# Second layer norm of a two-layer kernel on one core, with its turnings, copies and first projections, in two halves of four chunks

## The chip, the core and the metric

One core of a Trainium2 chip runs the whole program: two layers, each with a token mixer (attention, then a gated delta rule) and a mixture of experts. The metric is the device time of one execution in microseconds (us), lower is better, given as the median of several runs. The engines are named as in the profile: PE is TensorE (its weight loads are PEld), DVE VectorE, ACT ScalarE, POOL GpSimd, SP the engine that issues most of the DMAs.

## The reference, cut to what matters

```
x = L0_attn_x                                  # 1 x 1024 x 256
xn = _layernorm(x)
x = x + attention(xn) * silu(moe(xn))          # first layer
xn = _layernorm(x)                             # the second layer norm: (x - mean) / sqrt(var + 1e-5)
mixed = xn @ W_qkv;  z = xn @ W_z
beta = sigmoid(xn @ W_b);  a = xn @ W_a        # with the router: the "first projections"
...                                            # causal convolution, gated delta rule, norm, @ W_out
router_logits = xn @ Wr                        # 8 experts, top 2
x = x + s * silu(moe)
```

## The kernel before

The 1024 tokens lie as NC = 8 chunks of 128 tokens (one token in a partition), the 256 features as KT = 2 halves of 128. An `all_engine_barrier` separates the layers. Each engine has its own list of instructions in program order (`block.tensor`, `block.vector`, `block.scalar`, `block.gpsimd`, `block.sync`), and semaphores between them carry every dependence. No scheduler changes that order.

The change touches the first steps behind the barrier, in `stage_l1`:

1. DVE, `dve_layer_norm`: `bn_stats` of the 8 chunks of `x_nat` (L75), `bn_aggr` of each to mean and variance `bn_mv` (L78), then a wait for POOL, then `tensor_scalar` (L83): subtract the mean and multiply by `rstd`, chunk by chunk, into `xn_nat`. Each L75 and each L83 raises `s_l1` by one, so 16 means that the norm is done.
2. POOL, `pool_rsqrt_var`: variance plus epsilon (L89), then the power -1/2 (L90), for all 8 chunks in one instruction each (128x8).
3. PE waits for `s_l1` = 16, then turns `xn_nat` (L1452): 16 transposes of 128x128 into banks 2 to 5 of PSUM, first the 8 chunks of feature half k = 0 (two banks), then those of k = 1.
4. ACT copies each feature half from its two banks to `xnT` (L1711, 128x1024).
5. PE projects the router, beta and a logits (L1459): per chunk two matmuls 128x72, fp32, each of which shows as two records in the trace. Then come the 16 matmuls (32 records) of the first convolution group, `project(0, n)` (L1344), and the units of the mixture of experts: gate (L1418), up (L1428), the token weights (L1437), down (L1445).

DVE goes on behind the norm with L2080 to L2082 (`norm_w_half`, `taps`, from small DMAs), and then waits for the projections at L2020. POOL goes on with `memset` L1877 and six `affine_select` (L98, L100), which make `sel1`. SP issued the DMAs of small inputs and of `w_conv_st` at once behind the barrier. After the mixture of experts a loop (`Fori`) over the NK = 16 key heads takes the rest of the time.

Of the kernel before, what the change touches and what calls it, by code (L numbers as in the profile page):

```python
# [13 lines left out]
ALU = mybir.AluOpType  # L14
# [7 lines left out]
P = 128  # L22
T, D = 1024, 256
NC = T // P
KT = D // P
HALF = 512
# [20 lines left out]
LN_EPS = 1e-5  # L47
# [24 lines left out]
def dve_layer_norm(dve, step, x, st, mv, xn, s_var, s_rstd, rstd):  # L72

    for c in range(NC):
        step(dve.bn_stats(st[:, c, :], x[:, c, :]))  # L75
    step.wait()
    for c in range(NC):
        last = dve.bn_aggr(mv[:, c, :], st[:, c, :])  # L78
    last.then_inc(s_var, 1)
    dve.wait_ge(s_var, 1)  # L80
    dve.wait_ge(s_rstd, 1)
    for c in range(NC):
        step(dve.tensor_scalar(xn[:, c, :], x[:, c, :], mv[:, c, 0:1], rstd[:, c:c + 1],  # L83
                               ALU.subtract, ALU.mult))


def pool_rsqrt_var(nc, pool, step, mv, rstd, minus_half, s_var, s_rstd):
    pool.wait_ge(s_var, 1)
    step.link(nc.gpsimd.tensor_scalar(rstd[:, 0:NC], mv[:, :, 1], LN_EPS, None, ALU.add))  # L89
    nc.gpsimd.tensor_tensor(rstd[:, 0:NC], rstd[:, 0:NC], minus_half[:, 0:1].broadcast_to([P, NC]),  # L90
                            ALU.pow).then_inc(s_rstd, 1)
# [143 lines left out]
def stage_inputs(nc, m, x, w_attn, w_o, gate0, down0):  # L235

    with ExitStack() as ctx:
# [129 lines left out]
        def _(dve):  # L367
            step = Chain(dve, s_dve)
            dve.wait_ge(in_x, 16)
            dve_layer_norm(dve, step, m.x, m.st, m.mv, m.xn, s_var, s_rstd, m.rstd)  # L370
            step.wait()
            for n in range(3):
# [723 lines left out]
def stage_l1(nc, m, router1, w_ba, dt_bias, a_log, norm_w, w_tap, gu1, down1, w_conv, w_z, w_out, out):  # L1096

    with ExitStack() as ctx:
        def sb(name, shape, dt=F32):
            return ctx.enter_context(nc.sbuf_tensor(name, shape, dt))  # L1100

        def sem(name):
            return ctx.enter_context(nc.semaphore(name))

        ps = m.ps
# [38 lines left out]
        st = sb("S", [P, 2, P])  # L1144
# [20 lines left out]
        def floats(buffer, at, size, shape="", dt=F32, **dims):  # L1165
            ap = buffer[:, at:at + size]
            if dt is not F32:
# [32 lines left out]
        s_lnv, s_lnr, s_tr, s_xnT, s_proj = (sem("l1_var"), sem("l1_rstd"), sem("xn_transposed"), sem("xnT_made"),  # L1200
                                             sem("router_made"))
        s_l1, s_pool, s_zero, s_sel = sem("l1_dve_steps"), sem("l1_pool_steps"), sem("w3_zeroed"), sem("sel_made")
# [30 lines left out]
        s_zp, s_tz, s_zs, s_oz, s_var, s_rr, s_og = (sem("z_made"), sem("z_tanh"), sem("z_silu"), sem("oz_made"),  # L1233
                                                     sem("o_var_made"), sem("o_rsqrt_made"), sem("og_made"))
# [19 lines left out]
        def base(lv, e):  # L1254

            return ((4, 0)[e], (4, 0)[e], (4, 1)[e])[lv - FIRST]
# [4 lines left out]
        def two_banks(b):  # L1261
            return ps[:, b:b + 2, :].rearrange("p b n -> p (b n)")
# [71 lines left out]
        def _(pe):  # L1334
# [111 lines left out]
                                   start=i == 0 and c % 2 == 0, stop=i == TILES1 - 1 and c % 2 == 1)  # L1446
                mm.then_inc(s_dn, 1)

            pe.wait_ge(s_l1, 2 * NC)
            for k in range(KT):  # L1450
                for c in range(NC):
                    mm = pe.transpose(ps[:, 2 + 2 * k + c // 4, (c % 4) * P:(c % 4 + 1) * P],  # L1452
                                      m.xn[:, c, k * P:(k + 1) * P], m.ident[:])
                mm.then_inc(s_tr, 1)
            pe.wait_ge(in_r, 32)
            pe.wait_ge(s_xnT, 2)
            for c in range(NC):
                for k in range(KT):
                    mm = pe.matmul(ba_in[:, c // 4, c % 4, :], m.xnT[:, k, c * P:(c + 1) * P], wr[:, k, :],  # L1459
                                   start=k == 0, stop=k == KT - 1)  # L1460
# [3 lines left out]
            for u in range(MOE_UNITS):  # L1464
# [10 lines left out]
                if u == 5:  # L1475
                    pe.wait_ge(s_eg, 3)
                    for n in range(2):
                        mm = pe.transpose(ps[:, 3, NV * NC + n * P:NV * NC + (n + 1) * P],
                                          m.eg[:, 0, 16 * n:16 * n + 16, :].rearrange("p h c -> p (h c)"), m.ident[:])
                    pe.wait_ge(s_gcs, 1)  # L1480
                    for n in range(2):
                        mm = pe.transpose(ps[:, 2, n * P:(n + 1) * P], gc[:, n * P:(n + 1) * P], m.ident[:])
# [13 lines left out]
            with pe.Fori(0, NK) as i:  # L1496
# [9 lines left out]
                for b in range(4):  # L1506
# [4 lines left out]
                    for c in (2 * b, 2 * b + 1):  # L1511
                        mm = pe.matmul(ps[:, 4 + b, (c % 2) * 256:(c % 2 + 1) * 256], cv[:, 1, c * P:(c + 1) * P],
                                       cv[:, 0:2, c * P:(c + 1) * P], start=True, stop=True)
# [17 lines left out]
                for b, (bank, ks) in enumerate(SUB_BANKS):  # L1531
                    pe.wait_ge(s_ya, i * 4 + OUT_BANKS.index(bank) + 2)
                    for k in ks:
                        at, n = sub_columns(k)[1], BLK - 1 - k
                        mm = pe.matmul(ps[:, bank, at:at + UNITS * n], row[:, k, :], uc[:, :, k + 1:], start=True, stop=True)  # L1535
# [9 lines left out]
                for e in range(2):  # L1545
                    pe.wait_ge(s_p0 if e == 0 else s_p1, i + 1)
                    for j in range(NC // 2):
                        mm = pe.transpose(ps[:, 2 + e, j * P:(j + 1) * P], pd[:, e, 2 * j:2 * j + 2, :].rearrange("p c n -> p (c n)"), m.ident[:])
# [4 lines left out]
                for lv in range(FIRST, LEVELS - 1):  # L1553
                    s = 1 << lv
                    n0 = 2 * (lv - FIRST)
                    for e in range(2):
                        if lv > FIRST:
                            pe.wait_ge(s_yt, i * NT + n0 + e - 1)
                        pe.sem_inc(s_passed, 1)
                        for c in range(NC):  # L1560
                            for h in (LO, HI):
                                g, at, bank, slot, _, _ = place(lv, c, h)
                                dst = ps[g, bank + base(lv, e), slot * 32:(slot + 1) * 32].rearrange("p (b s) -> p b s", s=s)
                                mm = pe.matmul(dst, ua[h, e, c, 1, h], qd[h, e, c, :].rearrange("p (b t s) -> p b t s", t=2, s=s)[:, :, 0, :],
                                               start=True, stop=True)
                        mm.then_inc(s_x, 1)
                    for e in range(2):
                        pe.wait_ge(s_xt, i * ND + n0 + e + 1)
                        if lv > FIRST:
                            pe.wait_ge(s_pt, i * ND + n0 + e - 1)  # L1570
                        pe.sem_inc(s_passed, 1)
                        for c in range(NC):
                            for h in (LO, HI):
                                g, at, _, _, bank, slot = place(lv, c, h)
                                mm = pe.matmul(ps[h, bank + base(lv, e), slot * 32:(slot + 1) * 32], pd[g, e, at, :], xs32[g, e, at, :], start=True, stop=True)
                        mm.then_inc(s_y, 1)
                    if lv == FIRST:
                        project(i + 1, 7)
                    for e in range(2):
                        pe.wait_ge(s_yt, i * NT + n0 + e + 1)  # L1580
                        for j in range(NC // 2):
                            mm = pe.transpose(ps[:, 2 + e, j * P:(j + 1) * P], qd[:, e, 2 * j:2 * j + 2, :].rearrange("p c n -> p (c n)"), m.ident[:])
                        mm.then_inc(s_t, 1)

                for e in range(2):
                    pe.wait_ge(s_yt, i * NT + NT + e - 1)
                    pe.sem_inc(s_passed, 1)
                    for c in range(NC):
                        mm = pe.matmul(ps[HI, base(LEVELS - 1, e), c * 64:(c + 1) * 64], ua[LO, e, c, 1, HI], qd[LO, e, c, :], start=True, stop=True)  # L1589
                    mm.then_inc(s_x, 1)  # L1590
                project_z(i, 0)
                for e in range(2):
# [3 lines left out]
                    for c in range(NC):  # L1596
                        mm = pe.matmul(ps[LO, base(LEVELS - 1, e), c * 64:(c + 1) * 64], xs[HI, e, c, :], e_p[HI, e, c, HI], start=True, stop=True)  # L1597
# [6 lines left out]
                for c in range(NC):  # L1604
                    bank = 3 + c % 2
                    if c:
                        for e in range(2):
                            pe.wait_ge(s_S, i * 14 + 2 * c + e - 1)
                            mm = pe.matmul(ps[:, 1, e * P:(e + 1) * P], kqe[:, e, 1, c * P:(c + 1) * P], st[:, e, :], start=True, stop=True)  # L1609
# [14 lines left out]
                    for e in range(2):  # L1624
                        mm = pe.matmul(ps[:, 1, e * P:(e + 1) * P], e_p[:, e, c, :], vnat[:, e, c, :], start=True, stop=True)  # L1625
# [13 lines left out]
                    for e in range(2):  # L1639
                        mm = pe.matmul(ps[:, bank, e * P:(e + 1) * P], ua[:, e, c, 0, :], wsb[:, e, :], start=c == 0, stop=c == 0 or e == 1)  # L1640
# [9 lines left out]
        def _(act):  # L1650
# [55 lines left out]
                nc.scalar.activation(tanh_moe, m.yacc[:, 4 * half:4 * half + 4, :].rearrange("p c d -> p (c d)"), ACT.Tanh, scale=0.5  # L1706
                                     ).then_inc(s_tm, 1)

            for k in range(KT):
                act.wait_ge(s_tr, k + 1)  # L1710
                nc.scalar.copy(m.xnT[:, k, :], two_banks(2 + 2 * k)).then_inc(s_xnT, 1)  # L1711
            act.wait_ge(s_ab, 1)
            nc.scalar.activation(m.beta[:, 0:NV, :], m.beta[:, 0:NV, :], ACT.Exp, scale=-1.0).then_inc(s_eab, 1)
            nc.scalar.activation(ea, sa, ACT.Exp).then_inc(s_eab, 1)
# [37 lines left out]
            with act.Fori(0, NK) as i:  # L1752
# [24 lines left out]
                for e in range(2):  # L1777
                    act.wait_ge(s_qt, i * 2 + e + 1)
                    for h, odd, src in halves(e, 1):
                        last = nc.scalar.copy(qd[h, e, odd::2, :], src)  # L1780
# [3 lines left out]
                for n, (lv, e) in enumerate(DOUBLINGS[:NT]):  # L1784
# [5 lines left out]
                    else:  # L1790
                        for h, odd, src in halves(e):
                            last = nc.scalar.copy(e_p[h, e, odd::2, h], src)
# [26 lines left out]
        def _(pool):  # L1819
# [52 lines left out]
            l1 = Chain(pool, s_pool)  # L1872
            g.memset(raw[:, :, 0:TAPS - 1], 0.0).then_inc(s_init, 1)
            g.memset(w3f.rearrange("p c s -> p (c s)"), 0.0).then_inc(s_zero, 1)
            pool_rsqrt_var(nc, pool, l1, m.mv, m.rstd, m.minus_half, s_lnv, s_lnr)
            pool.wait_ge(s_l1, 2 * NC)
            l1.link(g.memset(sel1, 1.0))  # L1877
            pool_expert_rows(nc, l1, sel1, F1, E1)
# [44 lines left out]
            with pool.Fori(0, NK) as i:  # L1923
# [7 lines left out]
                for e in range(2):  # L1931
                    for half in range(2):
                        of = slice(4 * half, 4 * half + 4)
# [43 lines left out]
        def _(dve):  # L1977
            step = Chain(dve, s_dve)
# [96 lines left out]

            l1 = Chain(dve, s_l1)
            beta = m.beta[:, 0:NV, :]
            dve_layer_norm(dve, l1, m.x, m.st, m.mv, m.xn, s_lnv, s_lnr, m.rstd)
            dve.wait_ge(in_w, 64)
            l1.link(dve.tensor_scalar(m.norm_w[:], nw, 0.5, None, ALU.mult))  # L2080
            l1.link(dve.tensor_scalar(m.taps[:, 0:NK + 1], tap_in, 0.5, None, ALU.mult))
# [239 lines left out]
```

## Time and profile before

| | |
|---|---|
| runs shown | 1934.45, 1938.27, 1939.06 us; median 1938.27 |
| profiled execution: its own time | 1930.35 us |
| its span, first to last instruction | 1928.6 us |
| mean granted TensorE clock | 0.974 of full speed |
| busy share of the span | PE 92%, DVE 74%, ACT 51%, POOL 37% |
| second layer norm to last first projection | 529.22 to 546.21 us |

Times inside the profile count from the start of the span. An instruction's record runs from its start to its end. Records of one engine that follow each other overlap a little, since the next starts before the last one has drained. So a row "x8" of a timeline gives the stretch from the first start to the last end, and the mean of one can be longer than the spacing of their starts.

### The profile page before, as it was taken

To read this page: it belongs to the slowest core of one execution; us is meant where nothing else is said; L and a number is where in the kernel's file an instruction comes from. 1 tells how busy PE (TensorE), PEld (TensorE's weight loads), DVE (VectorE), ACT (ScalarE), POOL (GpSimd) and SP (SyncE) were. 2 spreads that over 40 slices of the span, in tenths; PEclk is the share of its full clock that TensorE was granted. 3 is DMA by queue.
4 is the path that set the end of the run, shared out by engine and by line. 5 is a ranking of instruction groups with operands and counts; after the bars stand their busy time and mean duration, and the time that the engine had idled before them with its cause. 6 is when DMAs were issued, how large, how long until landed. Compare 5 with 4: busy or idle time off the path is not lost.

```text
span 1928.6 us, 43598 instructions
## 1 busy us (share of the span) xinstructions
PE 1774.4 (92%) x14838; PEld 1284.5 (67%) x14838; DVE 1421.1 (74%) x2477; ACT 987.0 (51%) x2680; POOL 705.1 (37%) x870
## 2 busy tenths in 40 slices
PE   4578888899889999999999999999999999999997
PEld 3236665333545568777787787787877877877776
DVE  5776775111477578888888888888888888888887
ACT  1002223788522246566666565565665756656664
POOL 5640001120040224263362552643624616426334
PEclk9779998999989999999999999999999999999999
DMA  6725664010022310100100001001001010010010
GB/s 255 227 92 175 191 185 132 26 31 13 1 82 73 96 48 13 44 33 11 44 7 37 33 11 44 33 11 44 33 11 44 0 44 33 11 44 33 11 55 22
DMA packets 76374, 112.43 MB, mean 58 GB/s; under 512 B 24332, under 2 KB 57756, under 8 KB 73122
## 3 DMA queue, kind: packets, MB, share of 16 engines
q1 hardware_dynamic: 72810, 102.95, 16.1%
q0 software_dynamic: 3072, 8.39, 1.4%
q10 hardware_dynamic: 446, 0.48, 0.1%
q8 instruction: 28, 0.46, 0.1%
q14 instruction: 18, 0.15, 0.0%
HBM read 86.22 MB, written 28.73 MB: 60 GB/s over the span
## 4 chain that ended last, share of the span: by engine, by line
PE 55%; ACT 10%; issue 3%; DVE 3%; POOL 1%; DMA 0%; ACTq 0%; SPq 0%; POOLq 0%; DVEq 0%
PE ps L1344 9%; PE ps L1391 6%; PE ps L1401 4%; PE ps L1535 3%; PE ps L1638 3%; PE ps L1625 3%; PE ps L1640 3%; ACT gmask_Q L1780 2%; PE ps L1609 2%; PE ps L1614 2%; PE ps L1418 2%; PE ps L1428 2%; PE ps L1445 2%; PE ps L1597 2%; PE ps L1589 2%
## 5 line engine op out<-in xcount | busy, mean ns | idle before, releaser
L1860 POOL TENSOR_TENSOR kq_decayed<-conv,decay_rows 128x256 f32<-128x256 f32 x234 | 181.7, 801 | 452.2 <-PE ps L1638 452.2
L1989 DVE SCALAR_TENSOR_TENSOR conv<-raw,tap_st,conv 128x1024 f32<-128x1024 f32 x202 | 280.8, 1390 | 3.6
L1344 PE MATMUL ps<-xnT,w_conv_st 128*128 128x512 f32 x544 | 245.9, 596 | 0.0
L817 DVE TENSOR_REDUCE m_part<-ps 128x1 f32<-128x640 f32 (+7 forms) x176 | 176.1, 1027 | 67.8 <-PE ps L668 49.5
L1344 PEld LDWEIGHTS ps<-xnT,w_conv_st 128*128 128x128 f32 x544 | 98.2, 190 | 99.7 <-issue 94.9
L1020 ACT ACTIVATE probs<-ps 128x1024 f32<-128x1024 f32 (+1 forms) x192 | 142.1, 816 | 39.7 <-PE ps L944 17.8
L1401 PE MATMUL ps<-w_z_st,xnT 128*128 128x256 f32 x512 | 150.4, 396 | 0.0
L1659 ACT COPY raw<-ps 128x512 f32<-128x512 f32 x136 | 80.7, 593 | 123.3 <-PE ps L1344 122.5
L912 POOL DMA_INDIRECT slot_outputs<-scratch_slots_y,token_slots x32 | 30.4, 950 | 303.6 <-POOLq L497 207.4
L645 PE MATMUL ps<-k_stack,q_stack 128*128 128x512 bf16 (+3 forms) x384 | 103.3, 363 | 33.4 <-DVE m_part L817 18.1
L1391 PE MATMUL ps<-w_out_st,xn_nat 128*128 128x256 f32 x544 | 125.9, 384 | 6.9 <-ACT xn_nat L1692 6.9
L1954 POOL TENSOR_TENSOR o<-o,silu_z 128x256 f32<-128x256 f32 x128 | 120.8, 959 | 19.6 <-ACT o_squares L1686 19.6
L1773 ACT ACTIVATE v_nat<-ps,norm_k 128x128 f32<-128x128 f32 x256 | 69.9, 393 | 101.8 <-PE ps L1371 101.8
L1046 DVE COPY oT<-ps 128x1024 f32<-128x1024 f32 x8 | 9.8, 1225 | 149.4 <-PE ps L928 149.4
L1391 PEld LDWEIGHTS ps<-w_out_st,xn_nat 128*128 128x128 f32 x544 | 100.5, 190 | 28.3 <-issue 11.6
L1802 ACT COPY W<-ps 128x256 f32<-128x256 f32 x128 | 47.7, 373 | 133.3 <-PE ps L1625 132.0
L941 PE MATMUL ps<-q_stack,k_stack 128*128 (+3 forms) x384 | 92.3, 333 | 18.7 <-ACT probs L1020 15.7
L1934 POOL TENSOR_TENSOR k_nat_decayed<-k_nat,decays 128x512 f32<-128x512 f32 x64 | 96.0, 1530 | 17.2 <-DVEq L2131 16.0
L1998 DVE SCALAR_TENSOR_TENSOR conv<-tanh_conv,conv 128x1024 f32<-128x1024 f32 x67 | 94.4, 1409 | 7.3 <-ACT tanh_conv L1665 7.2
L941 PEld LDWEIGHTS ps<-q_stack,k_stack 128*128 (+1 forms) x384 | 34.0, 98 | 92.2 <-issue 67.8
L2241 DVE SCALAR_TENSOR_TENSOR S<-S,unit_scalars,ps 128x128 f32<-128x128 f32 x192 | 58.1, 344 | 49.0 <-PE ps L1638 47.8
L1945 POOL TENSOR_TENSOR gmask_Q<-a_own,block_mask_of_half 128x512 f32<-128x512 f32 x16 | 24.7, 1544 | 188.9 <-DVE a_own L2174 188.9
(356 smaller groups left out, 4330.1 us busy)
## 6 DMA issues: line engine op xcount, KB each, us to landing
decay_rows<-scratch_egc SPq DMA_DIRECT2D x17, 1024.0 KB, 4.6
w_conv_st<-in_w_conv SPq DMA_DIRECT2D x17, 512.0 KB, 3.2
scratch_slots_x<-yacc SPq DMA_DIRECT2D x8, 1024.0 KB, 15.0
slot_rows<-scratch_slots_x SPq DMA_DIRECT2D x16, 512.0 KB, 4.9
scratch_slots_y<-slot_outputs SPq DMA_DIRECT2D x16, 512.0 KB, 3.7
w_gate_up<-in_gu SPq DMA_DIRECT2D x8, 768.0 KB
w_gate_up<-in_gu SPq DMA_DIRECT2D x32, 192.0 KB
k_nat_decayed<-in_gu SPq DMA_DIRECT2D x22, 256.0 KB, 2.8
```

Source lines behind the costliest of these rows:

```text
L645: return pe.matmul(ps[:, bank, at:at + hi - lo], m.qst[:, REP * i + h, qt * P:(qt + 1) * P], m.kst[:, i, lo:hi], start=first, stop=last)
L817: dve.tensor_reduce(dst, src, AX.X, ALU.max).then_inc(s_max, 1)
L941: mm = pe.matmul(ps[:, bank, 0:w], m.kst[:, bass.ds(i, 1), kt * P:(kt + 1) * P], m.qst[:, bass.ds(i * REP + 2 * pair + q, 1), at:at + w], ...
L1020: nc.scalar.activation(pr[:, kt % 2, 2 * pair:2 * pair + 2, done:done + w], ps[:, 2 * (n % 3):2 * (n % 3) + 2, 0:w], ACT.Exp, scale=SCALE) ...
L1344: mm = pe.matmul(ps[:, 6 + n % 2, :], wc[:, k, (n // 2) * P:(n // 2 + 1) * P], m.xnT[:, k, (n % 2) * HALF:(n % 2 + 1) * HALF], start=k == ...
L1391: mm = pe.matmul(ps[:, OUT_BANKS[n], (c % 2) * D:(c % 2 + 1) * D], oT[:, e, c * P:(c + 1) * P], wo[:, e, :], start=e == 0, stop=e == 1)
L1401: mm = pe.matmul(ps[:, 5, 0:256], m.xnT[:, k, c * P:(c + 1) * P], wz[:, k, :], start=k == 0, stop=k == KT - 1)
L1860: op = g.tensor_tensor(kqe[:, e, :, at], cv[:, 0:2, at], egr[:, e, at].unsqueeze(1).broadcast_to([P, 2, P]), ALU.mult)
L1934: op = g.tensor_tensor(ke[:, e, of], knat[:, of], m.eg[:, 1, bass.ds(2 * i + e, 1), of].rearrange("p h c -> p (h c)") .unsqueeze(2).broadc ...
L1954: g.tensor_tensor(oc, oc, zs[:, c, :], ALU.mult).then_inc(s_oz, 1)
L1989: op = dve.scalar_tensor_tensor(out=cv[:, t, :], in0=raw[:, t, at:at + T], scalar=tap[:, t, at:at + 1], in1=cv[:, t, :], op0=ALU.mult, op1 ...
L1998: dve.scalar_tensor_tensor(out=cv[:, t, :], in0=thc[:], scalar=1.0, in1=cv[:, t, :], op0=ALU.add, op1=ALU.mult).then_inc(s_cvd, 1)
```

## The change

What was done for eight chunks is done for chunks 0 to 3 and then for chunks 4 to 7.

- DVE: statistics and aggregation of the first half, then those of the second, then the four normalisations of the first half, and of the second; each half waits for its own `rstd`.
- POOL: the addition and the power twice, 128x4 each.
- PE: the turnings half by half (within a half, k = 0 then k = 1), behind `s_l1` = 12 and 16. The projections of chunks 0 to 3 wait for two copies, those of chunks 4 to 7 for four.
- ACT: four copies of 128x512 in place of two of 128x1024, in the order of the turnings.

```diff
+def dve_layer_norm_halves(dve, step, x, st, mv, xn, s_var, s_rstd, rstd):
+    for half in range(2):
+        of = range(half * NC // 2, (half + 1) * NC // 2)
+        for c in of:
+            step(dve.bn_stats(st[:, c, :], x[:, c, :]))
+        step.wait()
+        for c in of:
+            last = dve.bn_aggr(mv[:, c, :], st[:, c, :])
+        last.then_inc(s_var, 1)
+    for half in range(2):
+        dve.wait_ge(s_var, half + 1)
+        dve.wait_ge(s_rstd, half + 1)
+        for c in range(half * NC // 2, (half + 1) * NC // 2):
+            step(dve.tensor_scalar(xn[:, c, :], x[:, c, :], mv[:, c, 0:1], rstd[:, c:c + 1],
+                                   ALU.subtract, ALU.mult))
+
+
+def pool_rsqrt_var_halves(nc, pool, step, mv, rstd, minus_half, s_var, s_rstd):
+    for half in range(2):
+        of = slice(half * NC // 2, (half + 1) * NC // 2)
+        pool.wait_ge(s_var, half + 1)
+        step.link(nc.gpsimd.tensor_scalar(rstd[:, of], mv[:, of, 1], LN_EPS, None, ALU.add))
+        nc.gpsimd.tensor_tensor(rstd[:, of], rstd[:, of], minus_half[:, 0:1].broadcast_to([P, NC // 2]),
+                                ALU.pow).then_inc(s_rstd, 1)
...
-            pe.wait_ge(s_l1, 2 * NC)
-            for k in range(KT):
-                for c in range(NC):
-                    mm = pe.transpose(ps[:, 2 + 2 * k + c // 4, (c % 4) * P:(c % 4 + 1) * P],
-                                      m.xn[:, c, k * P:(k + 1) * P], m.ident[:])
-                mm.then_inc(s_tr, 1)
+            for half in range(2):
+                pe.wait_ge(s_l1, NC + (half + 1) * NC // 2)
+                for k in range(KT):
+                    for c in range(half * NC // 2, (half + 1) * NC // 2):
+                        mm = pe.transpose(ps[:, 2 + 2 * k + half, (c % 4) * P:(c % 4 + 1) * P],
+                                          m.xn[:, c, k * P:(k + 1) * P], m.ident[:])
+                    mm.then_inc(s_tr, 1)
             pe.wait_ge(in_r, 32)
-            pe.wait_ge(s_xnT, 2)
             for c in range(NC):
+                if c % 4 == 0:
+                    pe.wait_ge(s_xnT, KT + c // 4 * KT)
                 for k in range(KT):
...
-            for k in range(KT):
-                act.wait_ge(s_tr, k + 1)
-                nc.scalar.copy(m.xnT[:, k, :], two_banks(2 + 2 * k)).then_inc(s_xnT, 1)
+            for half in range(2):
+                for k in range(KT):
+                    act.wait_ge(s_tr, half * KT + k + 1)
+                    nc.scalar.copy(m.xnT[:, k, half * HALF:(half + 1) * HALF], ps[:, 2 + 2 * k + half, :]).then_inc(s_xnT, 1)
```

The names in brackets below are the semaphores that a row waits for: `l1_dve_steps` is `s_l1`, `l1_var` is `s_lnv` (mean and variance made), `l1_rstd` is `s_lnr`, `xnT_made` is `s_xnT`. First DVE, from the barrier to its wait for the projections, before:

```order
L75 BN_STATS bn_st<-x_nat 128x6 x8
L78 BN_AGGR bn_mv<-bn_st 128x2 [waits l1_dve_steps]
L78 BN_AGGR bn_mv<-bn_st 128x2 x7
L83 TENSOR_SCALAR xn_nat<-x_nat,bn_mv,rstd 128x256 [waits l1_rstd,l1_var]
L83 TENSOR_SCALAR xn_nat<-x_nat,bn_mv,rstd 128x256 x7
L2080 TENSOR_SCALAR norm_w_half<-silu_z 128x1 [waits l1_small_in]
```

and DVE of the changed kernel at the same place (its line numbers are its own):

```order
L92 BN_STATS bn_st<-x_nat 128x6 x4
L95 BN_AGGR bn_mv<-bn_st 128x2 [waits l1_dve_steps]
L95 BN_AGGR bn_mv<-bn_st 128x2 x3
L92 BN_STATS bn_st<-x_nat 128x6 x4
L95 BN_AGGR bn_mv<-bn_st 128x2 [waits l1_dve_steps]
L95 BN_AGGR bn_mv<-bn_st 128x2 x3
L101 TENSOR_SCALAR xn_nat<-x_nat,bn_mv,rstd 128x256 [waits l1_rstd,l1_var]
L101 TENSOR_SCALAR xn_nat<-x_nat,bn_mv,rstd 128x256 x3
L101 TENSOR_SCALAR xn_nat<-x_nat,bn_mv,rstd 128x256 [waits l1_rstd,l1_var]
L101 TENSOR_SCALAR xn_nat<-x_nat,bn_mv,rstd 128x256 x3
```

The same instructions on the same data, with the first variances handed to POOL four `bn_stats` earlier, and both halves' statistics ahead of the first normalisation. Then PE, from the turnings (`xn_nat`) over the first projections (into `ps`, weights from `xnT`) to the first convolution group, before:

```order
L1452 MATMUL ps<-ident,xn_nat 128x128 [waits l1_dve_steps]
L1452 MATMUL ps<-ident,xn_nat 128x128 x15
L1459 MATMUL ps<-att_U,xnT 128x72 [waits xnT_made,l1_router_in]
L1459 MATMUL ps<-att_U,xnT 128x72 x15
L1344 MATMUL ps<-xnT,w_conv_st 128x512 [waits w_conv_in]
```

and PE of the changed kernel:

```order
L1480 MATMUL ps<-ident,xn_nat 128x128 [waits l1_dve_steps]
L1480 MATMUL ps<-ident,xn_nat 128x128 x7
L1480 MATMUL ps<-ident,xn_nat 128x128 [waits l1_dve_steps]
L1480 MATMUL ps<-ident,xn_nat 128x128 x7
L1488 MATMUL ps<-att_U,xnT 128x72 [waits xnT_made,l1_router_in]
L1488 MATMUL ps<-att_U,xnT 128x72 x7
L1488 MATMUL ps<-att_U,xnT 128x72 [waits xnT_made]
L1488 MATMUL ps<-att_U,xnT 128x72 x7
L1371 MATMUL ps<-xnT,w_conv_st 128x512 [waits w_conv_in]
```

Each of PE's two waits has become two, of which the first asks for half as much.

## Rows read from the trace of the kernel before

**Rows 1.** The page: busy time, share of the span, instructions.
```profile
PE 1774.4 (92%) x14838; PEld 1284.5 (67%) x14838; DVE 1421.1 (74%) x2477; ACT 987.0 (51%) x2680; POOL 705.1 (37%) x870
```

**Rows 2.** The chain that ended last, in order of time: start us, us, what.
```profile
529.22 2.73 DVE bn_st L75 x8
531.96 0.65 DVE bn_mv L78 x8
533.05 1.70 POOL rstd L90
534.85 2.68 DVE xn_nat L83 x8
537.60 3.67 PE ps L1452 x16
541.29 1.02 ACT xnT L1711
542.45 3.76 PE ps L1459 x32
```

**Rows 3.** The timeline: start us, us, what, count, [idle before <-releaser].
```profile
532.70 0.27 POOL L89 TENSOR_SCALAR rstd<-bn_mv 128x8 f32<-128x8 f32 x1 [2.74 <-DVE bn_mv L78]
537.58 1.28 POOL L1877 MEMSET att_U<- 128x1408 bf16 x1 [2.85 <-DVE norm_w_half L2080]
537.62 1.39 DVE L2081 TENSOR_SCALAR taps<-silu_z 128x272 f32<-128x272 f32 x1
539.05 1.27 DVE L2082 TENSOR_SCALAR taps<-silu_z 128x16 f32<-128x16 f32 x1
```

**Rows 4.** Groups of DVE, 529 to 542 us: count, busy us, mean ns.
```profile
L75 DVE BATCH_NORM_STATS2 bn_st<-x_nat 128x6 f32<-128x256 f32 x8 | 2.7, 416 | 1.2 <-PEq L203 1.2
L83 DVE TENSOR_SCALAR xn_nat<-x_nat,bn_mv,rstd 128x256 f32<-128x256 f32 x8 | 2.7, 414 | 2.2 <-POOL rstd L90 2.2
L78 DVE BATCH_NORM_AGGREGATE bn_mv<-bn_st 128x2 f32<-128x6 f32 x8 | 0.6, 154 | 0.0
```

**Rows 5.** Groups of POOL over the whole span, shapes apart: a power and a multiplication.
```profile
L1854 POOL TENSOR_TENSOR o_rsqrt<-o_rsqrt,minus_half 128x8 f32<-128x8 f32 x32 | 53.3, 1666 | 2.5
L1835 POOL TENSOR_TENSOR rsqrt_k_sq<-rsqrt_k 128x8 f32<-128x8 f32 x17 | 3.5, 203 | 1.3
```

**Rows 6.** DVE beside POOL: timeline of layer 0's norm, of the loop, and L83 overall.
```profile
13.61 3.67 POOL L231 MEMSET q_stack<- 128x4096 bf16 x1
...
716.17 1.54 POOL L1945 TENSOR_TENSOR gmask_Q<-a_own,block_mask_of_half 128x512 f32<-128x512 f32 x1 [21.29 <-DVE a_own L2174]
716.73 1.53 DVE L1987 TENSOR_SCALAR conv<-raw,tap_st 128x1024 f32<-128x1024 f32 x1
...
L83 DVE TENSOR_SCALAR xn_nat<-x_nat,bn_mv,rstd x16: 395/413/3681, 13.1 to 537.1; 128x256 f32<-128x256 f32 x16
```

**Rows 7.** One line's instructions: ns min/median/max, first and last start us.
```profile
L1452 PE MATMUL ps<-ident,xn_nat x16: 421/421/474, 537.6 to 540.8; 128*128 128x128 f32 x16
...
L1459 PE MATMUL ps<-att_U,xnT x32: 275/275/302, 542.4 to 545.9; 128*128 128x72 f32 x32
...
L1027 ACT COPY xnT<-ps x4: 586/586/587, 514.3 to 522.6; 128x512 f32<-128x512 f32 x4
```

**Rows 8.** Stretches: us, busy us (count) of each engine, granted clock, DMA.
```profile
537.50:541.95 4.45, 3.67 (x16) 3.27 (x16) 2.75 (x4) 1.67 (x2) 4.16 (x4) 0.50 1.06 383
541.95:546.10 4.15, 3.65 (x33) 3.69 (x34) 0.00 (x0) 0.35 (x1) 3.94 (x4) 1.00 0.07 21
```

**Rows 9.** DMA issues from 526 us: KB, us from issue to landing; issue of w_conv_st.
```profile
w_conv_st<-in_w_conv SPq DMA_DIRECT2D x1, 512.0 KB, 5.5
...
532.07 0.43 SPq L1291 DMA_DIRECT2D w_conv_st<-in_w_conv  x1
```

**Rows 10.** The timeline of PE at the loop's first pass.
```profile
688.41 3.50 PE L1512 MATMUL ps<-conv 128*128 128x256 f32 x8
...
692.79 1.89 PE L1512 MATMUL ps<-conv 128*128 128x256 f32 x8
```

More of the change, by code:

```diff
@@ L1874, in _ @@
             g.memset(w3f.rearrange("p c s -> p (c s)"), 0.0).then_inc(s_zero, 1)
-            pool_rsqrt_var(nc, pool, l1, m.mv, m.rstd, m.minus_half, s_lnv, s_lnr)
+            pool_rsqrt_var_halves(nc, pool, l1, m.mv, m.rstd, m.minus_half, s_lnv, s_lnr)
             pool.wait_ge(s_l1, 2 * NC)
@@ L2077, in _ @@
             beta = m.beta[:, 0:NV, :]
-            dve_layer_norm(dve, l1, m.x, m.st, m.mv, m.xn, s_lnv, s_lnr, m.rstd)
+            dve_layer_norm_halves(dve, l1, m.x, m.st, m.mv, m.xn, s_lnv, s_lnr, m.rstd)
             dve.wait_ge(in_w, 64)
```

## The prediction

> **What bounds the kernel now.** I read the page first: PE is busy for 92% of the span [rows 1], so only what keeps PE waiting, or slows it, can be won. Then the chain of waits in order of time, around the place of the change [rows 2]: from 529.22 to 537.53 us no step of the chain is PE's. The steps are DVE's statistics, its aggregation, POOL's power, DVE's eight normalisations. Then come PE's 16 turnings (3.67 us), ACT's second copy (1.02 us), and the first projections, which end at 542.45 + 3.76 = 546.21 us. The whole stretch from the barrier to there is 17.0 us, and everything behind it in the program waits for it. After that the chain is PE's own: convolution matmuls and the mixture of experts. The stretches [rows 8] show a second thing: the turnings ran at half of the clock (granted 0.50, the 1.2 GHz level), and full clock (2.4 GHz) was back from 541.95 us on, just before the projections. From the first turning to that moment passed 541.95 - 537.58 = 4.37 us.
>
> Everything behind 546.21 us I take to move as one piece. The experts' units and the loop hang on PE's semaphores in program order; the weights' DMAs of the later units are released by PE too. The gain is then the time by which the first convolution matmul starts earlier. What could hold it back is what does not hang on PE: `w_conv_st` was issued at 532.07 and takes 5.5 us to land [rows 9], so is there at 537.6 us, some 5 us before it is wanted. POOL's `sel1` follows the norm and is wanted only in the first unit of the experts, behind all 32 records of the convolution. DVE's L2081 and L2082 took to 540.32 us [rows 3], both stretched by POOL, and they start when the norm ends; even if the small DMAs that they wait for landed only at 537.6, they still end before the new end of the projections. In those three places the cost is nothing.
>
> **The change part by part.** The sum runs on the clock of the profiled execution.
>
> *DVE and POOL, first half.* Statistics follow each other every (2.73 - 0.42) / 7 = 0.33 us, aggregations every (0.65 - 0.15) / 7 = 0.07 [rows 2, 4]. Four statistics: 3 x 0.33 + 0.42 = 1.40; the drain to the first aggregation 0.03; four of these 3 x 0.07 + 0.15 = 0.36. The first variances are made at 529.22 + 1.79 = 531.01 instead of 532.61. POOL's addition followed 0.09 us behind that, the power 0.35 us behind the addition [rows 2, 3]. So the first power starts at 531.45. The second drain costs DVE 0.1 us, and the second variances are made at 532.76.
>
> *The power for four columns* is in no row. For eight it is 1.67 us, in all 32 instances of the loop; a multiplication of the same shape, on the same engine, takes 0.20 [rows 5]. Lower bound 0.20, upper bound 1.68. As the two rows differ by 1.46 us with eight columns and the operation is the only difference, I let that part go with the columns: 0.20 + 0.73 = 0.93 us. The first power ends at 532.38, while DVE is still at its second statistics: hidden. DVE can begin the first normalisation at 532.76.
>
> *DVE beside POOL.* This is where the new order costs something. Before, DVE was idle while POOL made the power. Now POOL's second addition (532.85) and second power (533.20 to 534.13) fall beside the first normalisations. Do the two engines work side by side? The rows say no for this kind of instruction. In layer 0 the same L83 took 3.68 us instead of 0.41 beside a memset of POOL of 3.67 us; in the loop a `tensor_scalar` of DVE lasted until 0.55 us behind the end of POOL's multiplication; L2081 ended 0.15 us behind the end of POOL's memset [rows 3, 6]. So a normalisation that meets POOL's instruction ends about 0.15 us behind it. Step by step, normalisations follow each other every (2.68 - 0.41) / 7 = 0.32 us: number 1 begins at 532.76 and ends at 533.26 behind the addition; number 2 begins at 533.17 and ends at 534.28 behind the power; numbers 3 and 4 begin at 534.19 and 534.51. The first half is done at 534.92, the second at 534.83 + 3 x 0.32 + 0.41 = 536.20 (before: 537.53). Without this blocking, half one would be done at 532.76 + 1.37 = 534.13; it costs 0.8 us. The statistics beside POOL's first power are not slowed: L75 averaged 416 ns [rows 4] with a POOL memset beside the first ones, and their spacing is even.
>
> The Trainium skill bears on this (page "SBUF — State Buffer", section "Who interferes with whom"): VectorE and GpSimd share a pair of SBUF ports; a VectorE instruction in a two-port mode (it names `tensor_scalar`) and one of GpSimd exclude each other, and whoever issues first holds the pair for the whole instruction. By the rule as by rows 6 the power would block the normalisations, and the sum is 3.6 us below; if it did not hold for a power, it is 4.4 us (B). This is a rule that speaks against overlapping those two steps, and rows 3 and 6 agree with it.
>
> *PE.* The first turning comes 0.05 us behind the first half, at 534.97. Turnings at half clock follow each other every (540.8 - 537.6) / 15 = 0.216 us [rows 7]. Eight take 1.73 us, to 536.70, when the second half (536.20) is there: no gap. All 16 take 3.46. The projections' first weights are turned long since (two copies of 0.59 us behind the first eight turnings), so they follow at once: 534.97 + 3.46 = 538.43, against 542.45 before. That is 4.0 us. The copy which used to stand between, and the 0.15 us behind it, are gone from the path; the fourth copy ends about 0.8 us behind the last turning, and the first 16 records of the projections take 16 x 0.112 = 1.8 us, so it is hidden. Cost of the two further copies (4 x 0.59 against 2 x 1.01): nothing, the same cover.
>
> *The clock.* Before, the projections ran wholly at full clock, 0.112 us apart [rows 7, 8]. Now they begin 3.46 us behind the first turning. If full clock is back 4.37 us behind the first turning again, at 539.34, 0.9 us of them run at half clock, which costs 0.45 us.
>
> Sum: 4.0 - 0.45 = 3.6 us, and the profiled execution would give 1930.35 - 3.6 = 1926.8 us. It lies 7.9 us below the median of the runs shown, so the median goes to 1938.27 - 3.6 = **1934.7 us**, 0.19% less. A measurement of this kernel tells no change from one of up to about 0.3%, or 5.8 us, so this is "within".
>
> **The rivals.**
>
> A. *The power does not shrink* (1.68 us for four columns): the first ends at 533.13, the second runs from about 533.47 to 535.15 and holds normalisation 1 or 2 up. The first half is done near 535.95, the first turning at 536.01, the projections begin at 539.47: 3.0 - 0.45 = 2.5 us. For it: POOL's powers all read 1.67 and none is smaller. Against it: the large step from multiplication to power, which must be work on elements. Median 1935.8.
>
> B. *The power does not hold DVE up*: first turning 534.18, projections from 537.64, 4.8 - 0.45 = 4.4 us; median 1933.9. For it: in the loop no power stood beside such an instruction of DVE, so the trace has no instance. Against it: a memset, a multiplication of POOL and the rest of [rows 3, 6] all held DVE up.
>
> C. *The clock returns no earlier than before* (541.95 us): the projections run at half speed for 3.5 us and lose 1.75; gain 2.3, with A 1.7. For it: its moment hangs on more than the first turning, and I have one instance. Median 1936.0.
>
> D. *Something behind eats it*, so that the result is within 1 us of before: a wait that does not move with PE. Nearest is the loop's first pass, where a dip of the clock stretched four matmuls to 3.50 us from 1.89 [rows 10]; it may fall otherwise, by up to 1.6 us either way. Median 1938.
>
> E. *Slower*: half clock persists. The place is the projections and the convolution matmuls behind them. The 4.0 us are used up if it lasts 8 us from 538.43, to about 546.5; beyond, each us costs another half, and 0.3% slower needs it until 558 us, for a median of 1944. Against it: the clock came back with PE busy for 3.67 of 4.45 us and idle at the end [rows 8], while the turnings and the projections now join without a gap.
>
> **How the numbers follow.** Forecast 0.55, A 0.15, B 0.10, C 0.11, D 0.05, E 0.02, and 0.02 for a gain beyond all of these. A to D and the forecast end within 0.3% by themselves. But runs of one kernel lay 4.6 us apart, 0.24%, and the profiled one lower still; so a true 0.1% to 0.2% may be measured as more than 0.3%. I give 0.15 of the chance to faster, 0.80 to within, 0.05 to slower. Known costs put the median between 1933.4 (B with a return of the clock in time) and 1937; the spread of the runs adds some 4 us below and 2 above: 1929.5 to 1938.8.
>
> **What would show it.** In the profile after: the four-column power at 0.93 us, or at 1.67 for A; one of the first four normalisations over 1 us long, its end 0.15 us behind the second power; the first turning near 535.0; the turnings without a gap; the first projection 3.5 us behind the first turning and its records closer together after the clock's return; the first convolution matmul near 542.6, and the same distance from there to the end as before (to within 1.6 us). The prediction is wrong if that distance changes by more, or if PE waits again for the second half or for `w_conv_st`.

## The result and the profile after

The changed kernel took 1927.49 us in the median (6 runs, 1923.87 to 1932.14), the kernel before 1936.26 (6 runs, 1933.76 to 1939.06). The ratio is 0.9954, 95% interval 0.9941 to 0.9966: 0.46% or 8.8 us faster, where I had forecast 3.6 us and a change within 0.3%. The time lies below my range.

The profiled execution of the changed kernel tells another story. It is the slowest of its six (1932.14 us), with a span of 1930.4 us against 1928.6 us before. The timeline of its stage, from the barrier on (start us, us, what, count, [idle before <-releaser]):

```profile
530.58 1.41 DVE L92 BATCH_NORM_STATS2 bn_st<-x_nat 128x6 f32<-128x256 f32 x4 [1.23 <-PEq L230]
532.84 1.06 POOL L110 TENSOR_TENSOR rstd<-rstd,minus_half 128x4 f32<-128x4 f32 x1
534.02 1.36 DVE L101 TENSOR_SCALAR xn_nat<-x_nat,bn_mv,rstd 128x256 f32<-128x256 f32 x4
534.20 0.31 POOL L109 TENSOR_SCALAR rstd<-bn_mv 128x4 f32<-128x4 f32 x1 [0.30 <-DVE bn_mv L95]
534.59 1.04 POOL L110 TENSOR_TENSOR rstd<-rstd,minus_half 128x4 f32<-128x4 f32 x1
535.44 3.71 PE L1480 MATMUL ps<-ident,xn_nat 128*128 128x128 f32 x16 [8.07 <-DVE xn_nat L101]
535.75 1.38 DVE L101 TENSOR_SCALAR xn_nat<-x_nat,bn_mv,rstd 128x256 f32<-128x256 f32 x4 [0.36 <-POOL rstd L110]
538.95 6.94 PE L1488 MATMUL ps<-att_U,xnT 128*128 128x72 f32 x32
545.68 1.15 PE L1371 MATMUL ps<-xnT,w_conv_st 128*128 128x512 f32 x1
```

Counted from the first statistics, as everything below is, the turnings start at 4.86 us (before: 537.58 - 529.22 = 8.36, [rows 2, 3]) and the projections at 8.37 (13.23). The first half's four normalisations took 1.36 us, beside a POOL addition and the first 0.8 us of a power: nothing stretched them. But the projections took 6.94 us where [rows 2] has 3.76. The stretches of this execution show why (columns as in [rows 8]):

```profile
535.40:538.90 3.50, 3.46 (x16) 3.29 (x17) 2.71 (x7) 1.74 (x3) 1.87 (x3) 0.50 0.90 296
538.90:545.60 6.70, 6.70 (x34) 6.70 (x33) 1.02 (x1) 0.61 (x2) 6.40 (x5) 0.50 0.72 257
545.60:548.20 2.60, 2.60 (x5) 1.19 (x5) 1.95 (x6) 0.83 (x3) 2.40 (x2) 0.50 0.00 0
548.20:552.20 4.00, 4.00 (x11) 1.76 (x10) 2.20 (x10) 1.34 (x4) 3.94 (x7) 1.00 0.00 0
```

PE was busy without a gap from 535.44 us on and still ran at half clock (1.2 GHz) until 548.2 us, 12.8 us later, through all the turnings, all the projections and 2.5 us of convolution. So the 4.9 us by which the projections started earlier were 0.5 us when the experts' first matmul began (30.15 us, before 30.61). This is not rival C, which had full clock back at 541.95 us, but the mechanism of rival E: half clock through the projections and into the convolution, 9.3 us from the first projection on, where E had 8 us use the gain up. The mean clock of this execution was 0.971, that of the other five 0.976 to 0.979, so those were probably different. I made two theories of it. Theory 1: the schedule gives 4 to 5 us, and when full clock returns in this stage differs from execution to execution, with better odds in the new order. Theory 2: the schedule's 4 to 5 us are all, the rest is the spread of the runs.

### The profile page after: what moved, and what is told of

It is laid out like the page before. It is cut to its first block, busy times and chain, and to the rows that moved or that the text cites. A ratio compares the mean times of both kernels' runs of the same rounds, so it can differ in the third digit from the quotient of the medians.

```text
span 1930.4 us, 43603 instructions
## 1 busy us (share of the span) xinstructions
PE 1778.4 (92%) x14838; PEld 1286.0 (67%) x14838; DVE 1420.2 (74%) x2477; ACT 987.2 (51%) x2682; POOL 706.0 (37%) x872
## 4 chain that ended last, share of the span: by engine, by line
PE 56%; ACT 10%; issue 3%; DVE 3%; POOL 1%; DMA 0%; ACTq 0%; SPq 0%; POOLq 0%; DVEq 0%
PE ps L1371 9%; PE ps L1418 6%; PE ps L1428 5%; PE ps L1564 3%; PE ps L1667 3%; PE ps L1654 3%; PE ps L1669 3%; PE ps L1638 2%; ACT gmask_Q L1810 2%; PE ps L1643 2%; PE ps L1445 2%; PE ps L1455 2%; PE ps L1472 2%; PE ps L1626 2%; PE ps L1618 2%
```

## The experiments

### Both kernels again

No edit.

> The kernel before, unchanged. Theory 1 (the clock's return differs from execution to execution, and the order of before often gets it late): its time is that of before (ratio 1.00 within 0.1%), and its profile shows full clock back at another distance from the first turning than 4.4 us, with the projections L1459 then above 3.8 us. Theory 2 (the measured 0.46% is the spread of the runs, the true gain is the 4 to 5 us by which the projections start earlier): ratio 1.00 too, and runs of the same kernel far apart.

> The changed kernel, unchanged. Theory 1: again 0.4 to 0.5% faster than before (7 to 10 us). Theory 2: 0.2 to 0.25% (4 to 5 us). Both: the projections start 4.9 us earlier behind the barrier than before; how long they take goes by the clock.

Measured on one chip, against 35 runs of before (median 1937.09, 1929.14 to 1941.42): the copy of before 1.001 (0.9994 to 1.0027), the changed kernel 0.9964 (0.9949 to 0.9979), between what the two theories say. Their profiles were what told. PE's timeline of the copy of the kernel before:

```profile
541.37 3.67 PE L1452 MATMUL ps<-ident,xn_nat 128*128 128x128 f32 x16 [11.57 <-DVE norm_w_half L2080]
546.24 7.07 PE L1459 MATMUL ps<-att_U,xnT 128*128 128x72 f32 x32 [1.19 <-ACT xnT L1711]
553.10 15.61 PE L1344 MATMUL ps<-xnT,w_conv_st 128*128 128x512 f32 x32
```

and of the copy of the changed kernel:

```profile
535.18 3.71 PE L1480 MATMUL ps<-ident,xn_nat 128*128 128x128 f32 x16 [8.07 <-DVE xn_nat L101]
538.69 4.10 PE L1488 MATMUL ps<-att_U,xnT 128*128 128x72 f32 x32
542.62 13.95 PE L1371 MATMUL ps<-xnT,w_conv_st 128*128 128x512 f32 x32
```

The roles are changed: here before has projections of 7.07 us and a convolution of 15.61, with full clock back 15.1 us behind the first turning, and the changed kernel 4.10 and 13.95, with full clock back after 4.4 us. The profile on which I had predicted was the other case of the kernel before. In the 35 runs of before, the time at half clock (from each run's mean clock and span: 2 x (1 - clock) x span, mean 106 us) and the time of the run go together, with a correlation of 0.81 and 0.32 us of time per us at half clock. The copy of the changed kernel had 93.5 us at half clock in the mean of its 12 runs. Both are figures of the whole execution, and do not say in which stage the clock differed.

### One part of the change at a time

`norm_only` has the new norm on DVE and POOL, with PE's and ACT's part as before; `pe_only` the reverse:

```diff
 # pe_only, against the changed kernel
-            dve_layer_norm_halves(dve, l1, m.x, m.st, m.mv, m.xn, s_lnv, s_lnr, m.rstd)
+            dve_layer_norm(dve, l1, m.x, m.st, m.mv, m.xn, s_lnv, s_lnr, m.rstd)
-            pool_rsqrt_var_halves(nc, pool, l1, m.mv, m.rstd, m.minus_half, s_lnv, s_lnr)
+            pool_rsqrt_var(nc, pool, l1, m.mv, m.rstd, m.minus_half, s_lnv, s_lnr)
```

> Only DVE's and POOL's part: norm in halves, turnings, copies and projections whole. Turnings start 6.6 us behind the barrier (8.4 before, 4.9 changed), the projections 11.5 (13.2, 8.4). Theory 1 (the order's few us, and beside them the chance that full clock returns while the turnings run): the order gives 1.75 us, the chance of the clock is that of before, since the gap between turnings and projections is still there; ratio 0.999. Theory 2 (most of the gain is in the norm): ratio 0.996.

> Only PE's and ACT's part: turnings, copies and projections in halves, norm whole. Turnings start 7.0 us behind the barrier, projections 10.5, directly behind them. Theory 1: the order gives 2.7 us and the gap is closed, so that the clock's chance is that of the changed kernel; ratio 0.997. Theory 2: 0.9985.

Measured, against 30 runs of before on one chip (median 1940.3): `norm_only` 0.9981 (0.9968 to 0.9995), `pe_only` 0.9969 (0.9953 to 0.9986). The starts came as worked out: turnings at 6.60 and 7.07 us, projections at 11.47 and 10.53. Of the two it is PE's part that gave more, as theory 1 says, though the intervals overlap. The profiles were again of both kinds. PE's timeline of `norm_only`, and below it that of `pe_only`:

```profile
544.33 3.67 PE L1479 MATMUL ps<-ident,xn_nat 128*128 128x128 f32 x16 [9.80 <-DVE norm_w_half L2107]
549.20 7.07 PE L1486 MATMUL ps<-att_U,xnT 128*128 128x72 f32 x32 [1.19 <-ACT xnT L1738]
```

```profile
541.06 3.67 PE L1480 MATMUL ps<-ident,xn_nat 128*128 128x128 f32 x16 [10.28 <-DVE xn_nat L83]
544.53 4.34 PE L1488 MATMUL ps<-att_U,xnT 128*128 128x72 f32 x32
```

### The gap filled, with no step moved

```diff
 # b_fill, against the kernel before
+            for _ in range(3):
+                pe.matmul(ps[:, 7, :], m.identb[:], m.future[:].unsqueeze(1).broadcast_to([P, 4, P]), start=True, stop=True)
             pe.wait_ge(in_r, 32)
             pe.wait_ge(s_xnT, 2)
```

> The kernel before, with three idle bf16 matmuls of 128x512 (0.43 us each at half clock) in the gap of 1.6 us between the last turning and the first projection. They move nothing else. Theory 1 (what keeps half clock on is a thin stretch of PE: gap and 128x72 projections): the turnings' stretch is lengthened, full clock is back before the projections end in most executions, ratio 0.998 (3 to 4 us won with no step moved). Theory 2: no difference, ratio 1.000.

Measured: 0.9975 (0.9959 to 0.9991), median 1931.16 against 1937.55 us for 23 runs of before. PE's timeline and two stretches:

```profile
535.41 3.67 PE L1452 MATMUL ps<-ident,xn_nat 128*128 128x128 f32 x16 [11.57 <-DVE norm_w_half L2082]
538.87 1.23 PE L1456 MATMUL ps<-future,identb 128*128 128x512 bf16 x3
540.27 3.76 PE L1461 MATMUL ps<-att_U,xnT 128*128 128x72 f32 x32 [0.17 <-ACT xnT L1713]
```

```profile
535.40:539.70 4.30, 4.29 (x18) 3.71 (x19) 2.68 (x3) 1.60 (x2) 4.08 (x4) 0.50 0.88 318
539.70:544.00 4.30, 4.13 (x35) 3.76 (x34) 0.00 (x0) 0.43 (x1) 4.09 (x4) 1.00 0.01 4
```

The turnings start at 8.36 us and the projections at 13.23, to the hundredth as before: no step of the computation is earlier. Still the kernel is 0.25%, some 4.8 us (1.7 to 7.9), faster, which theory 2 cannot give. Time at half clock fell by 10.6 us in the mean (93.6 against 104.2), and 10.6 us at half clock hold 5.3 us of loss at most. This shows a part of the clock apart from the schedule, in the timed runs. The one profile could not: its experts' first matmul comes at 30.61 us, as in the profile that I predicted from. Whether it is the closed gap or the three dense matmuls as such that help is not separated.

### Idle matmuls that keep the clock

These put fp32 matmuls of 128x512 without use behind the barrier, and in the last four kernels ahead of it too:

```diff
 # b_fit, against the kernel before (a_fit: 5 in place of 9)
+            for _ in range(2):     # behind the last project_y, ahead of the barrier
+                pe.matmul(ps[:, 0, :], m.ident[:], m.w_o[:].rearrange("p k d -> p (k d)"), start=True, stop=True)
...
+            for _ in range(9):     # ahead of the wait for the norm
+                pe.matmul(ps[:, 7, :], m.ident[:], m.x[:, 0:2, :].rearrange("p c d -> p (c d)"), start=True, stop=True)
```

> The changed kernel with 6 idle matmuls of 128x512 fp32 on PE between the barrier and the first turning, so that full clock is back before the turnings end. Theory 1: the spread of the clock's return in this stage goes away; projections 3.8 us long, ratio to before 0.992 to 0.995 (10 to 15 us), and the mean clock of its runs above that of the unchanged one. Theory 2: only the turnings (1.7 us) and a part of the projections become shorter, 2 to 3 us below the changed kernel: ratio 0.996.

> The kernel before with 10 such idle matmuls in its longer gap. Theory 1: it wins more by this than the changed kernel does, 5 to 8 us (ratio 0.996 to 0.9975), and the distance between it and the changed kernel with idle matmuls shrinks to the 4 us that the order alone is worth. Theory 2: it wins 2 to 3 us (ratio 0.9985), and the distance stays as that of the unchanged kernels.

> The changed kernel with idle matmuls ahead of the barrier (4) and behind it (9), so that the clock need not fall in the gap. If it does not fall: turnings from 4.9 us behind the barrier at 0.11 us each, projections from 7.6, convolution from 11.2, experts from 25.0 us, against 26.1 us in the best profile so far; theory 1 says a ratio of 0.993 to 0.995. Theory 2: the clock of this stage is not what differs between runs, ratio 0.996.

> The kernel before with such idle matmuls, 4 ahead and 18 behind. If the clock stays full: turnings from 8.4 us, projections from 11.3, experts from 28.9 us; theory 1: 4 us above the changed kernel with the same matmuls, which is what the order alone is worth, and 6 to 8 us below before (ratio 0.996 to 0.997). Theory 2: 7 to 8 us above the changed kernel with the same matmuls.

> The kernel before with idle matmuls that fit the gap: 2 ahead of the barrier, 9 behind it, 0.86 us each at full clock. Theory 1: turnings from 8.4 us behind the barrier, experts' first matmul at 28.9 us in every execution; ratio 0.996 to 0.997.

> The changed kernel with idle matmuls that fit its gap: 2 ahead of the barrier, 5 behind it. Theory 1: turnings from 4.9 us behind the barrier, experts' first matmul at 24.9 us, 4.0 us below before with fitted idle matmuls and 2 to 3 us below the changed kernel; ratio 0.994 to 0.995, the fastest so far. If it only equals the changed kernel, the clock's return there was no longer a loss on average.

I had sized the idle matmuls of `warm` and `keep` wrongly. One is two records of 0.43 us at full clock, 0.86 together, and I had counted 0.43. So they held the turnings up: those started at 8.23 (`a_warm`), 10.50 (`b_warm`), 7.95 (`a_keep`) and 15.71 us (`b_keep`). Each paid for full clock with a later start:

| kernel | ratio to before | 95% interval | turnings start, us | experts start, us |
|---|---|---|---|---|
| a_warm | 0.9956 | 0.9941 to 0.9971 | 8.23 | 27.47 |
| b_warm | 0.9986 | 0.9971 to 1.0001 | 10.50 | 31.03 |
| a_keep | 0.9962 | 0.9946 to 0.9977 | 7.95 | 27.19 |
| b_keep | 0.9999 | 0.9984 to 1.0014 | 15.71 | 36.23 |
| b_fit | 0.9975 | 0.9958 to 0.9991 | 8.36 | 32.28 |
| a_fit | 0.9945 | 0.9924 to 0.9966 | 4.86 | 24.85 |

`b_keep` tells most: turnings 7.3 us later, and no slower than before within its interval (at full clock throughout, its experts started 2.2 us behind the mean of the kernel before's profiles below, 34.0 us). `a_fit` has the lowest median (1925.56 us) of all, and its timeline shows the stage at full clock throughout:

```profile
528.41 4.53 PE L1479 MATMUL ps<-x_nat,ident 128*128 128x512 f32 x10 [1.64 <-PEq L230]
533.12 1.09 PE L1484 MATMUL ps<-ident,xn_nat 128*128 128x128 f32 x8 [0.18 <-DVE xn_nat L101]
534.86 1.09 PE L1484 MATMUL ps<-ident,xn_nat 128*128 128x128 f32 x8 [0.65 <-DVE norm_w_half L2114]
535.79 3.69 PE L1492 MATMUL ps<-att_U,xnT 128*128 128x72 f32 x32
```

It beats the changed kernel in the profile (24.85 us against 25.9 at best), but by the intervals the two cannot be told apart. `b_fit` missed its 28.9 us, in an instructive way. Its stretches:

```profile
540.00:543.20 3.20, 1.97 (x16) 1.74 (x17) 2.70 (x3) 1.93 (x2) 3.03 (x3) 1.00 1.08 386
543.20:545.45 2.25, 2.23 (x20) 2.25 (x21) 0.00 (x0) 0.00 (x0) 2.18 (x2) 1.00 0.37 139
545.45:548.00 2.55, 2.55 (x14) 2.55 (x14) 0.00 (x0) 0.00 (x0) 2.41 (x3) 0.50 0.00 0
548.00:552.20 4.20, 4.20 (x7) 1.84 (x7) 2.42 (x6) 1.24 (x4) 3.98 (x4) 0.50 0.00 0
```

The clock was full when the projections began, and fell in the middle of them, though PE was "busy" throughout: ahead of that point lay a gap of 1.2 us and 20 records of 128x72. It came back only 6.8 us later, from 552.3 us on.

### More profiles of the two kernels

No edit but a comment; one profiled execution each.

> The changed kernel again, one look. Theory 1: full clock back between 4 and 13 us behind the first turning; experts' first matmul between 26.1 and 30.2 us behind the barrier.

> The kernel before, one look. If the clock's return is what differs: either the experts' first matmul comes 30.6 us behind the barrier, or 33 to 36 us; the late one in more than half of the looks.

> The kernel before, another look, expected as the first: the experts' first matmul 30.6 us behind the barrier, or 33 to 36 us.

> The changed kernel, one look: the experts' first matmul 26.1 us behind the barrier, or 28 to 30.2 us; the early one in more than half of the looks.

> The changed kernel, another look, expected as the last: the experts' first matmul 26.1 us behind the barrier, or 28 to 30.2 us.

> The kernel before, one more look: the experts' first matmul again at 33 to 36 us behind the barrier rather than at 30.6 us, if the late return of the clock is its usual case.

> The changed kernel, one more look: the experts' first matmul at 26 to 27 us behind the barrier rather than at 30 us, if the early return of the clock is its usual case.

With the profiles of the other runs of the same two kernels, and all counted from the first statistics:

| kernel | length of the projections (first to last start), us | experts' first matmul, us |
|---|---|---|
| before: the profile predicted from | 3.49 | 30.61 |
| before: b_again | 6.65 | 35.54 |
| before: b_look1 | 4.45 | 33.96 |
| before: b_look2 | 4.61 | 33.96 |
| before: b_look3 | 6.65 | 35.87 |
| changed: the profile after | 6.51 | 30.15 |
| changed: a_again | 3.82 | 26.08 |
| changed: a_look1 | 6.52 | 30.00 |
| changed: a_look2 | 3.60 | 25.86 |
| changed: a_look3 | 4.05 | 27.11 |
| changed: a_look4 | 6.52 | 30.18 |

Before: mean 34.0; changed: mean 28.2; difference 5.8 us, with a standard error of about 1.3. The best case of the one differs from the best of the other by 4.75 us, the worst by 5.7. Before was in its best case in one profile of five, the one I had predicted from. That the changed kernel is early in more than half came out in three of six, so "its usual case" was too strong. `b_look1` shows how before can be late though full clock had come back (stretches):

```profile
540.70:544.60 3.90, 3.67 (x16) 3.27 (x16) 2.77 (x4) 1.10 (x2) 3.65 (x3) 0.50 1.08 389
544.60:548.00 3.40, 2.33 (x21) 2.37 (x22) 0.00 (x0) 0.92 (x1) 3.19 (x4) 0.99 0.21 75
548.00:550.30 2.30, 2.30 (x13) 2.30 (x13) 0.00 (x0) 0.00 (x0) 2.23 (x2) 0.52 0.00 0
550.30:554.90 4.60, 4.60 (x8) 2.02 (x8) 1.99 (x7) 1.58 (x5) 4.38 (x8) 0.50 0.00 0
```

Full clock returned just behind the turnings, and fell again at 548.1 us, behind the gap and 21 records of the thin projections; it stayed at half for 6.8 us, into the convolution. The new order has no gap there; in its six profiles the clock did not fall again in this stage.

The time of the whole execution is another matter: `a_look1` and `a_look4` took 1938.0 and 1937.6 us, as long as the three executions `b_look1` to `b_look3` (1937.4 to 1938.4), and `a_look2` and `a_look3` 1932.3 and 1932.1. The two slow ones had the late clock, and came to this stage latest of all (536.8 and 536.9 us).

## Why the prediction was wrong, step by step

- **What bounds, and that the rest moves as one piece: right.** From the experts' first matmul to the last matmul of PE before and changed differ by 0.5 us in their early profiles (before 1393.26 - 30.61 = 1362.7 us, `a_again` 1389.23 - 26.08 = 1363.2). In all eleven profiles this distance is 1361.9 to 1364.0 us before and 1362.2 to 1363.5 changed, with means of 1363.0 and 1363.1. So rival D is out: the dip of the clock at the loop's first pass did fall otherwise, for it is in all five profiles of before and in none of the six changed ones (`a_again` has 1.99 us where [rows 10] has 3.50), but by the second pass it had cost nothing. The covers held: the changed kernel's DVE waited 0.36 us for the second power and 0.37 us for the small DMAs, both hidden.
- **First half's statistics and hand-over: right.** POOL's first power was forecast 2.23 us behind the first statistics and came at 2.26.
- **The power for four columns: right in kind.** 1.04 to 1.06 us, forecast 0.93, so rival A is out: the cost falls with the columns. A straight line through the two sizes (1.05 and 1.67 us) gives an estimate of 0.4 us for the fixed part.
- **"DVE beside POOL": wrong.** I put 0.8 us on the normalisations waiting for POOL's power. The line's instructions in the changed kernel (ns min/median/max) are as those of [rows 4]:

```profile
L101 DVE TENSOR_SCALAR xn_nat<-x_nat,bn_mv,rstd x8: 394/410/412, 534.0 to 536.7; 128x256 f32<-128x256 f32 x8
...
L110 POOL TENSOR_TENSOR rstd<-rstd,minus_half x2: 1044/1050/1056, 532.8 to 534.6; 128x4 f32<-128x4 f32 x2
```

  Rival B was right, with turnings forecast at 4.96 us and found at 4.86, and projections at 4.8 us earlier, found 4.86. A memset and a multiplication on POOL hold DVE up ([rows 3, 6]); the power of 4 columns did not. By the Trainium skill (page "SBUF — State Buffer", section "Who interferes with whom"), whoever issues first gets the shared pair for the whole instruction, and the other fully blocks; the trace does not agree for this power, and here the measurement decides. Whether that lies in the operation or in its small operands is not separated. The trace of before had a hint that I did not use: in layer 0, L83 took 3681 and 1115 ns beside a memset of 3.67 us and a cast of 1.08 us, but 395 to 415 ns beside shorter instructions of POOL, of 0.15 to 0.38 us.
- **"Turnings without a gap, projections at once behind them": right.** 3.5 us from first turning to first projection in every profile of the changed kernel.
- **The clock's term is the one that failed most.** I took one profile (full clock back 4.37 us behind the first turning, and kept) as what the kernel before does, and charged the new order 0.45 us for it. It was that kernel's best case, and that the profile I had was that one is chance. Its profiles gave 3.7 to 15.8 us, two of them with a second fall. From its best case before loses 3.4 us in the mean of its profiles, the changed kernel from its own (25.86) 2.4. The term should have been a gain of about 1 us (by these profiles, with a standard error of 1.3), with a spread of several.
- **"The sum against one execution": the same mistake, seen from outside.** The profiled execution lay 7.9 us below the median, and I carried the sum over as if the two differed in nothing that the change touches.

What adds up: the projections start 4.86 us earlier in every profile, the experts 4.75 us earlier in the best cases and 5.8 us in the mean of the profiles. The timed runs gave 8.8 us (6.6 to 11.4) and, by the ratio 0.9964, 7.0 us (4.1 to 9.9). The profiles and the second comparison agree; the 8.8 us are above both, within what their intervals allow.

Against the forecast, 1934.7 us, the measured 1927.5 is 7.2 us lower. The two failed terms give 2.2 of it (5.8 us in place of 3.6). 2.0 are the level that I counted from: the three runs shown had a median of 1938.27 us, all six 1936.26. The other 3.0 us stay open. They do not lie behind this stage, where the two kernels take the same time. Ahead of it neither changes the code, but the start of the stage came between 529.2 and 536.9 us in these eleven profiles, a wider range than that of the experts' start in either kernel (5.3 and 4.3 us). What sets it, no run here shows; in the profiles the changed kernel came to it 2.4 us later in the mean, which hides a part of its gain there.

## What to carry to other kernels

Where PE starts at half clock, look at the gaps between its first pieces of work as well as at the microseconds of the schedule: here three matmuls of no use in one gap (1.2 us of idle PE) won about 5 us (1.7 to 7.9), no less than the new norm alone. No other kernel was tried. Before a change next to such a place is priced, look at several executions; a profile that lies below all its timed runs, as mine did, may show the best case of what varies.

## What the runs showed of the hardware

- A busy PE is no guarantee of full clock. Half clock lasted 12.8 us of unbroken PE records in the profile after, when these were 16 turnings of 128x128 and 32 records of 128x72, each with its own weights of 128 columns. It rose only some 2.5 us into matmuls of 128x512.
- The clock also fell while PE was busy, among records of 128x72 that followed a gap of 1.2 us (`b_fit`, `b_look1`).
- At half clock those projections take twice as long, 0.21 us a record against 0.11.
- POOL's power on 128x4 takes 1.05 us, on 128x8 1.67. The one on 128x4 did not hold DVE's `tensor_scalar` up (394 to 412 ns beside it).
